# A cross-attention and FFN kernel whose attention loop holds two batches a turn

## What was changed

The attention's loop held one batch and turned 14 times. Now it holds two, with the variable i, for the batches 2i+1 and 2i+2, and turns 7 times. Each batch has the same list of units as before, and the batches come in the same order; this holds for the programs of all five engines, since all of them are made by the function below. The first and last batches are as they were.

```diff
         body(0, batch_units(True, False), list(v_end), list(m_end))
-        with engine.Fori(1, batches - 1) as b:
-            body(b, batch_units(False, False), list(v_end), list(m_end))
+        with engine.Fori(0, (batches - 2) // 2) as i:
+            body(2 * i + 1, batch_units(False, False), list(v_end), list(m_end))
+            body(2 * i + 2, batch_units(False, False), list(v_end), list(m_end))
         v_last = [("v", 0, 1, KT - 2), ("v", 0, 1, KT - 1)]
         body(batches - 1, batch_units(False, True), list(v_end), list(m_end))
```

## The computation

```python
def reference(x, ctx_1024, ...):
    x = x + _L0_xattn_ref(_layernorm(x, axis=-1), ctx_1024, ctx_1024, ...)   # x: (16, 224, 512), ctx: (16, 750, 512)
    x = x + _L0_ffn_ref(_layernorm(x, axis=-1), L0_ffn_w_gate, L0_ffn_w_up, L0_ffn_w_down)
    return x

def _L0_xattn_ref(q, k, v, Wq, bq, Wk, bk, Wv, bv, Wo, bo):
    qh, kh, vh = proj(q, Wq, bq), proj(k, Wk, bk), proj(v, Wv, bv)
    scores = jnp.einsum('bhqd,bhkd->bhqk', qh, kh) / math.sqrt(D_K)
    out = jnp.einsum('bhqk,bhkd->bhqd', jax.nn.softmax(scores, axis=-1), vh)
    return out.transpose(0, 2, 1, 3).reshape(B, -1, D_MODEL) @ Wo.T + bo
```

## The kernel as it stood

| | before |
|---|---|
| median of 3 runs | 2343.65 us (2338.21 to 2351.19) |
| profiled execution, its own time | 2341.8 us |
| its span | 2339.8 us |
| TensorE matmul busy | 2206.3 us, 94% |
| TensorE weight load busy | 1866.8 us, 80% |
| VectorE busy | 1802.4 us, 77% |
| ScalarE busy | 845.3 us, 36% |
| GpSimd busy | 199.9 us, 9% |
| mean granted TensorE clock | 0.986 of full speed |
| instructions | 50409 |

### Profiler output for the unedited kernel

The page is one execution under the profiler, slowest core; times in us unless marked ns, Lnnn a source line. Parts: engine busy times, 40 slices in busy tenths (PEclk is TensorE's granted clock), DMA queues, the critical chain, the costliest instruction groups (busy, mean ns, idle before and its releaser), DMA issues. The chain is left out here.

```text
span 2339.8 us, 50409 instructions
## 1 busy us (share of the span) xinstructions
PE 2206.3 (94%) x17444; PEld 1866.8 (80%) x17444; DVE 1802.4 (77%) x3107; ACT 845.3 (36%) x1677; POOL 199.9 (9%) x226
## 2 busy tenths in 40 slices
PE   5999999999999999999999999975999999999998
PEld 4888788887888888888888788853788888888886
DVE  5767777777677776777767777747999999999986
ACT  4544444454444444444445444433111111111111
POOL 1110111110101101111110110100000000000000
PEclk9999999999999999999999999987999999999999
DMA  5343434434344344343443434325010100100100
GB/s 161 100 119 87 120 84 118 121 81 125 94 108 123 80 124 111 91 116 88 114 121 90 120 85 119 88 75 159 17 38 27 38 29 27 40 27 27 36 18 27
DMA packets 124001, 197.38 MB, mean 84 GB/s; under 512 B 29776, under 2 KB 72272, under 8 KB 121280
## 3 DMA queue, kind: packets, MB, share of 16 engines
q1 hardware_dynamic: 123840, 194.86, 30.0%
HBM read 75.67 MB, written 23.33 MB: 42 GB/s over the span
## 5 line engine op out<-in xcount | busy, mean ns | idle before, releaser
L611 DVE TENSOR_REDUCE row_max<-max_bank 112x1 f32<-112x376 f32 (+1 forms) x1024 | 523.0, 541 | 347.8 <-PE max_bank L470 342.8
L536 ACT ACTIVATE probs<-score_bank 125x448 f32<-125x448 f32 x768 | 404.7, 543 | 319.5 <-PE score_bank L485 311.7
L470 PE MATMUL max_bank<-k_high,q_masked 128*112 128x376 f32 (+1 forms) x1024 | 313.0, 353 | 17.1 <-DVE row_max L611 12.8
L485 PE MATMUL score_bank<-qstack,kstack 100*128 100x224 f32 x1536 | 301.7, 281 | 27.6 <-issue 23.7
L485 PEld LDWEIGHTS score_bank<-qstack,kstack 100*128 100x128 f32 x1536 | 262.6, 190 | 59.6 <-issue 51.6
L1145 ACT ACTIVATE f_act_gate<-gate_bank 128x512 f32<-128x512 f32 (+1 forms) x84 | 47.3, 563 | 516.4 <-PE up_bank L1100 516.4
L500 PE MATMUL pv_bank<-probs,values 125*32 125x224 f32 x3072 | 225.1, 366 | 9.2 <-ACT probs L536 9.2
L1100 PE MATMUL gate_bank<-ffn_gate_hi,f_xqt 128*128 128x512 f32 (+1 forms) x672 | 218.9, 387 | 8.1 <-DVE f_xqt L1206 8.1
L444 PE MATMUL proj_bank<-wv_hi,ctx_hi 128*128 128x256 f32 x768 | 221.2, 288 | 4.3 <-DVE wo_lo L690 4.3
L506 PE MATMUL pv_bank<-probs,ones 125*32 125x224 f32 x3072 | 219.4, 358 | 0.0
L444 PE MATMUL proj_bank<-wv_hi,ctx_lo 128*128 128x256 f32 x768 | 216.6, 282 | 0.0
(11 more groups left out here) (121 smaller groups left out, 4166.1 us busy)
## 6 DMA issues: line engine op xcount, KB each, us to landing
kstack<-k_high SPq DMA_DIRECT2D x512, 93.8 KB, 2.2
ctx_raw<-in_ctx SPq DMA_DIRECT2D x16, 1500.0 KB, 6.9
kstack<-k_low SPq DMA_DIRECT2D x256, 93.8 KB, 2.2
qstack<-q_part SPq DMA_DIRECT2D x768, 28.0 KB, 1.9
ffn_quant<-fw_share SPq DMA_DIRECT2D x48, 176.0 KB, 1.9
fw_raw<-ffn_quant SPq DMA_DIRECT2D x33, 256.0 KB, 4.1
xn<-in_x SPq DMA_DIRECT2D x16, 448.0 KB, 7.9
res<-in_x SPq DMA_DIRECT2D x16, 448.0 KB, 4.0
```

The source lines that it names most:

```text
L470: nc.tensor.matmul(out[0:QH, 0:hi - lo], q_masked[t % 2][:, j, half * QH:(half + 1) * QH], k_part[t % 2][0][:, lo:hi], start=True, stop=Tr ...
L485: last = nc.tensor.matmul(score_bank[j % 2][:, k * SQ:(k + 1) * SQ], kstack[t % 2][0:STK, j, kt * KW:kt * KW + P], qstack[t % 2][:, j, :], ...
L536: nc.scalar.activation(probs[p][:, j, :, :], score_bank[j % 2][0:KW, 0:2 * SQ].rearrange("p (k q) -> p k q", k=2), ACT.Exp, scale=float(DK ...
L611: nc.vector.tensor_reduce(row_max[:, half, j, kh:kh + 1], mbank[0:QH, 0:KSPLIT[kh + 1] - KSPLIT[kh]], AX.X, ALU.max).then_inc(max_reduced, 1)
```

## Forecast, written ahead of the run

The prediction took TensorE, busy for 94% of the span, to bound the attention. Its terms, 12.8 + 4.7 - 2 = 15.5 us off 2343.65, gave 2328 us, between 2318 and 2338.

## Timing with the edit

About level: a run takes 0.38% less time than it did.

The changed kernel took 2334.72 us (median of 22 runs, 2325.60 to 2345.25), the kernel before 2346.07 us (median of 22, 2333.91 to 2354.36). The ratio is 0.9962, with a 95% interval of 0.9948 to 0.9976: 8.9 us off, between 5.6 and 12.2, while the medians lie 11.35 us apart. The two profiled executions differ by 5.2 us of span (2339.8 and 2334.6).

The account below looks back on a forecast made before the run.

Parts of the forecast that it names:

- Seven stops go, 12.8 us: TensorE's idle stops at the attention loop's return fall from 13 to 6, saving 1.82 us each, 12.8 us.
- The clock's term, 4.7 us: Half clock on TensorE followed 5 of 13 returns; seven fewer stops save 4.7 us, limits 8.7 saved and 1.5 lost.
- Small waits on VectorE, 2 us: In the attention loop, small waits on VectorE that the stops had hidden take back 2 us of the gain.
- More arithmetic for the semaphore values: Register arithmetic from 2i+1 and 2i+2 delays TensorE's instructions 2 us a batch, 28 us, about 2356 us; little chance.

## Afterwards

### Why the prediction was right in direction and too large

The prediction said that the kernel gets 15.5 us faster (0.66%), with 0.75 for more than 0.5%. Measured were 0.38% (0.24 to 0.52) by the ratio, 8.9 us, and 11.35 us by the medians of 22 executions each. The main cause of the gain is that TensorE's stops at the loop's return fell from 13 to 6 and from 23.7 to 12.5 us. The main cause of the shortfall is that VectorE then waits for two loads that the stops had covered, a share of the feed-forward weights and the next batch's x. VectorE's row maxima of the scores come late by it, and TensorE's waits for them in the loop rose from 8.9 to 14.4 us. With both loads issued earlier these waits fell to 7.4 us, and the two-batch kernel took 2321.76 us (0.9907 of the kernel before) where the one-batch kernel with the same loads gained nothing (1.0001).

A join is the place where one batch runs into the next. In the two-batch loop seven joins lie inside a turn and six at the return.

- **Seven stops go, 12.8 us: right, and a little too large.** TensorE stopped 1.82 us a return before, and with batches 1 to 14 written out without a loop it has no such stop, and the kernel took 2322.01 us, 0.9896 of the kernel before. The measured saving is 23.7 - 12.5 = 11.2 us, since the six stops that are left average 2.08 us, one of them 3.08. The Trainium skill's page "Advanced Engine Details and Errata", section Control Flow Timing, gives about 108 ns for a compare-and-branch. The measured stop is many times that, so the branch's own time does not explain it. Its page "Runtime: NRT & Kernel Launch", section Instruction fetch mechanics, says that an engine's instructions are streamed in by its sequencer, so that a long program need not fit in the engine's instruction memory. The run without a loop agrees: its attention has 0 us in which TensorE stands without a matmul and waits for no engine. In the same 1300 us of the attention the instruction queue moved 122 packets of 16 KB with 13 returns, 110 with 6, and 96 without a loop, so about two more for each return. That TensorE stands because instructions are fetched anew at the loop's head fits these counts, but is argued from them; no run changed the fetch alone, and the counts don't say whose instructions the packets hold.

- **The clock's term, 4.7 us: the size came out near, partly by luck.** The prediction counted half clock (1.2 of 2.4 GHz) after 5 of 13 returns in one trace and took that share for the seven stops that go. In the three traces of one-batch loops it was 5, 8 and 9 of 13 returns. In those of two-batch loops it was 4 of 6 in three traces and 0 of 6 in the one with both loads early. A share per return is no constant. Over all runs the mean granted clock was 0.9834 for the kernel before (46 runs, timed beside the experiments) and 0.9858 for the changed one (22 runs). The time lost to the clock is about (1 - 0.9834) x 2345 = 38.9 us and (1 - 0.9858) x 2335 = 33.2 us, an estimate of 5.7 us gained. A batch with such a stretch lasts about 1.5 us longer (96.32 against 94.86).

- **Small waits on VectorE, 2 us: this step failed.** Measured are 14.4 - 8.9 = 5.5 us more of TensorE's waits for the maxima. Against the prediction's terms the stops are 1.6 us short, the clock 1.0 us over, and this one 3.5 us short, so it is most of the miss. The sum 11.2 + 5.7 - 5.5 = 11.4 us, an estimate from one pair of traces and the mean clocks, is near the difference of the medians, 11.35, and above the 8.9 of the ratio. The pair of traces by itself has 5 and 4 stretches of half clock: 11.2 + 1.5 - 5.5 = 7.2 us, and the loop's 13 intervals from one ctx load to the next became 6.8 us shorter.

  The reasoning was that VectorE is 77% busy and so has slack, and that the join of batches 0 and 1, which has no branch, shows no new wait. But the stretch that was read ended 2 us after the join, and VectorE's first wait comes some 6 us behind it, its second after 27. Both can be seen in the trace of the kernel before, at the very join that was read. These are VectorE's rows there, the share first and then x. The third row is the same wait for the share at the join of batches 14 and 15, behind the loop, which has no return either:

```profile
151.48 0.52 DVE L834 TENSOR_REDUCE fw_amax<-fw_share 128x22 f32<-128x352 f32 x1 [0.87 <-DMA fw_share<-in_gate]
...
172.81 0.69 DVE L666 BATCH_NORM_STATS2 stats<-xn 112x6 f32<-112x512 f32 x1 [3.02 <-DMA xn<-in_x]
...
1487.62 0.52 DVE L834 TENSOR_REDUCE fw_amax<-fw_share 128x22 f32<-128x352 f32 x1 [2.43 <-DMA fw_share<-in_gate]
```

  The 0.87 us did not yet reach TensorE; the 3.02 us did, with a wait of 0.32 us, and so did the 2.43 us, with 0.97. At the changed kernel's seven joins inside a turn the wait for the share was 1.45 to 3.04 us, and the five longest of them (1.96 us and more) were followed by a wait of 0.52 to 1.61 us on TensorE. The waits for x were 2.18 to 3.52 us and reached TensorE where they were above 3 us. SyncE's four stacking transfers (copies of key parts) ahead of the share's load took 2.41 us at the join of batches 0 and 1 and about 2.4 to 3.7 at those of the changed kernel. What makes them that long was not tried.

- **Why one load was not enough.** With only the share's load early, the kernel took 2336.24 us, no less than the changed kernel's 2334.72. VectorE got through the share's steps and then stood 2.8 to 6.2 us for x, which SyncE issues some 19 us after the join, behind 20 stacking transfers and the 1500 KB of ctx. The two waits are in series on VectorE: part of what the first gives back, the second takes, and TensorE's waits for the maxima stayed at 13.9 us. One batch took 98.01 us: TensorE stood 2.38 us for VectorE in it, and the granted clock then fell to half.

- **The clock in the early loads' gain.** Where neither loop waits for the loads, two batches a turn are worth 2342.98 - 2321.76 = 21.2 us. By the traces and mean clocks of these two kernels 11.2 us of that are stops and about 10.3 us are clock, an estimate.

- **More arithmetic for the semaphore values: did not show.** The strongest case for a slower kernel was 28 us of register work on TensorE, 2 us a batch. With both loads early, a batch with a join inside a turn lasts 92.63 us on average; in the run without a loop, where all these values are constants, the shortest batch took 92.72.

### What to carry to other kernels

A stop on the bounding engine is also time in which the others and the transfers catch up. Before its removal is summed, walk along each engine, in the order of its program, for at least a quarter of a batch behind the place, and list how much margin every load has there. Here the two waits came 6 and 27 us behind the join, in batches of 95 us. The average busy share doesn't tell it. If a fix of one wait gives nothing, look for the next wait of the same engine before the theory is dropped, and try both together, in the old and in the new kernel.

### What the runs showed of the hardware

A return of TensorE's loop cost 1.5 to 3.1 us without a matmul, in bodies of one batch and of two. It was not constant from turn to turn: with two batches a turn the six were 1.85, 2.02, 1.70, 3.08, 1.73 and 2.07 us. Each return came with about two more 16 KB packets in the instruction queue than code without a loop had (122 packets with 13 returns, 110 with 6, 96 with none).

After a stop the granted clock fell to half in some turns and not in others of the same kernel, and in the profiled run with both loads early in none of six. It also fell without a return: with the share's load alone early, TensorE stood 2.38 and 0.86 us for VectorE inside a turn, and the clock of the next two windows of 2 us was 0.68 and 0.50. These stretches may account for part of the scatter of single executions, which was 20 us for each of the two kernels: the slowest of the changed kernel's 22 had a mean clock of 0.980, the fastest 0.988.
